# Graph attention on one core: where VectorE's register loads stand in a step

## What was changed

Each of the three sets of loads moves one step ahead, and off the head of the step: the four slots stand behind the product L926, the one number behind the weighing L882, the four block numbers behind the reduction L940. The first step's numbers are loaded ahead of the loop. In a draining step the block numbers of the next step are loaded behind the weighing.

```diff
             def draining_step(n):
 
-                blocks = blocks_of(EngineType.DVE, dve, n - LAG - 1)
+                blocks = seen["blocks"]
                 weigh(n)
+                load_blocks(n + 1)
                 if starts_batch(n):
...
+            seen = {"blocks": None, "places": None, "need": None}
+
+            def load_places(n):
+                if live(n):
+                    seen["places"] = numbers(EngineType.DVE, dve, n, 2 * GI, 3 * GI, 0, TR - 1)
+
+            def load_need(n):
+                if live(n):
+                    dve.wait_ge(rec_in[n // GB % BR], 16 * (n // GB // BR + 1))
+                    seen["need"] = V.value_load(rec[0:1, n // GB % BR, n % GB, GI:GI + 1], min_val=KNOWN + 1, max_val=NTG + KNOWN + GI)
+
+            def load_blocks(n):
+                if live(n - LAG - 1):
+                    seen["blocks"] = blocks_of(EngineType.DVE, dve, n - LAG - 1)
+
             def step(n):
                 j = n // GB
                 here = live(n)
-                blocks = blocks_of(EngineType.DVE, dve, n - LAG - 1) if live(n - LAG - 1) else None
+                blocks, places, need = seen["blocks"], seen["places"], seen["need"]
                 if here:
-                    places = numbers(EngineType.DVE, dve, n, 2 * GI, 3 * GI, 0, TR - 1)
-                    need = V.value_load(rec[0:1, j % BR, n % GB, GI:GI + 1], min_val=KNOWN + 1, max_val=NTG + KNOWN + GI)
                     dve.wait_ge(e_ps, n + 1)
...
                                     p_qd[:].rearrange("e (i h c) -> e i h c", i=GI, h=H), ALU.mult).then_inc(prod_done, 1)
+                load_places(n + 1)
                 add_item(n, 2 - 2 * late, blocks)
                 weigh(n)
+                load_need(n + 1)
                 if late:
                     add_item(n, 1, blocks)
...
                 if late:
                     add_item(n, 3, blocks)
+                load_blocks(n + 1)
                 softmax(n, 2)
 
             dve.wait_ge(setup, 9)
+            load_places(0)
+            load_need(0)
```

## The computation

```python
h = relu(layernorm(x))
q, k, v = ((h @ W + b).reshape(n, H, C) for W, b in ((Wq, bq), (Wk, bk), (Wv, bv)))
e = (edge_attr @ We).reshape(-1, H, C)
alpha = einsum('ehc,ehc->eh', q[dst], k[src] + e) / sqrt(C)
ex = exp(alpha - segment_max(alpha, dst)[dst])
alpha = ex / (segment_sum(ex, dst)[dst] + 1e-16)
agg = segment_sum((v[src] + e) * alpha[:, :, None], dst)
out = agg.reshape(n, HID) + (h @ Wskip + bskip)
g = gelu(gelu(out @ W1 + b1) @ W2 + b2)
result = x + out + g
```

## Baseline

| | |
|---|---|
| time, median of 3 runs | 2431.54 us (2431.27 to 2431.63) |
| the profiled execution: its own time, span | 2429.75 us, 2428.0 us |
| PE busy | 1911.3 us (79%) |
| DVE busy | 1984.1 us (82%) |
| ACT busy | 1649.2 us (68%) |
| POOL busy | 1573.8 us (65%) |
| mean granted TensorE clock | 0.979 of full speed |

### Profiler output for the unedited kernel

How to read it: one execution, slowest core, us unless ns; L and a number is a source line. 1 busy time by engine, 2 the same in 40 slices (tenths; PEclk the granted TensorE clock), 3 DMA queues, 4 the chain that set the end, 5 groups by cost and what they waited for, 6 DMA issues and landing times. The chain is left out here.

```text
span 2428.0 us, 64204 instructions
## 1 busy us (share of the span) xinstructions
PE 1911.3 (79%) x14040; PEld 1574.0 (65%) x14040; DVE 1984.1 (82%) x5692; ACT 1649.2 (68%) x5236; POOL 1573.8 (65%) x1652
## 2 busy tenths in 40 slices
PE   6867777877887777777777777877777777887779
PEld 2346666666776666666666666666666666666644
DVE  7858888888888888888888888888888888888866
ACT  4546776777777767676777777777677777776636
POOL 4237777766767666676666776767767766677314
PEclk9989999999999999999999999999999999999979
DMA  8856444444444444444444444444444444444228
GB/s 214 242 171 182 121 118 122 118 113 112 117 110 116 108 113 113 105 117 113 109 112 111 115 115 110 116 110 115 112 111 115 112 115 112 111 112 114 62 76 244
DMA packets 406228, 299.31 MB, mean 123 GB/s; under 512 B 266444, under 2 KB 354374, under 8 KB 405744
## 3 DMA queue, kind: packets, MB, share of 16 engines
q0 software_dynamic: 76912, 211.15, 30.6%
q1 hardware_dynamic: 328960, 84.17, 15.6%
HBM read 265.21 MB, written 33.65 MB: 123 GB/s over the span
## 5 line engine op out<-in xcount | busy, mean ns | idle before, releaser
L785 POOL DMA_INDIRECT tkv<-kv_rows,sidx x1564 | 1491.8, 954 | 630.2 <-issue 485.3
L911 DVE TENSOR_TENSOR sums<-tkv,p_e 128x256 f32<-128x256 f32 x1664 | 588.6, 416 | 302.4 <-DMA tkv<-kv_rows,sidx 165.8
L1081 PE MATMUL p_qd<-qt,st 128*128 x3328 | 490.7, 292 | 78.2 <-DVE sums L926 77.0
L970 ACT ACTIVATE onehot<-iota_f,ndl 128x128 f32<-128x128 f32 x1664 | 526.4, 389 | 9.3 <-DMA ndl<-item_nodes 9.2
L811 DVE TENSOR_TENSOR acc<-acc,p_ag 128x132 f32 x1640 | 463.1, 282 | 65.3 <-DVE acc L811 13.6
L1081 PEld LDWEIGHTS p_qd<-qt,st 128*128 128x128 f32 x3328 | 414.8, 195 | 151.3 <-issue 146.8
L1067 PE MATMUL p_e<-we,at 128*128 128x128 f32 x832 | 193.6, 315 | 358.5 <-DVE sums L911 358.2
L1104 PE MATMUL p_ag<-wv,onehot 128*128 128x132 f32 x3280 | 458.6, 281 | 21.0 <-DVE acc L811 14.9
L1104 PEld LDWEIGHTS p_ag<-wv,onehot 128*128 128x128 f32 x3280 | 411.8, 193 | 33.2 <-DVE acc L811 25.2
L1067 PEld LDWEIGHTS p_e<-we,at 128*128 128x128 f32 x832 | 125.0, 189 | 444.9 <-issue 256.6
L998 ACT ACTIVATE wv<-sums,ex 128x33 f32<-128x33 f32 x1664 | 394.6, 313 | 11.0 <-issue 11.0
(11 more groups left out here) (168 smaller groups left out, 1294.6 us busy)
## 6 DMA issues: line engine op xcount, KB each, us to landing
tkv<-kv_rows,sidx POOLq DMA_INDIRECT x1564
araw<-in_edge_attr_dram SPq DMA_DIRECT2D x384, 64.0 KB
kv_rows<-nodes SPq DMA_DIRECT2D x13, 896.0 KB, 4.4
skip<-skip_rows SPq DMA_DIRECT2D x24, 256.0 KB, 3.3
x<-in_x_dram SPq DMA_DIRECT2D x24, 256.0 KB, 3.6
out_dram<-res SPq DMA_DIRECT2D x24, 256.0 KB, 2.6
skip_rows<-nodes SPq DMA_DIRECT2D x13, 448.0 KB, 5.5
xs<-in_x_dram SPq DMA_DIRECT2D x29, 128.0 KB, 3.3
```

Of the source, the lines that this page charges most:

```text
L785: nc.gpsimd.indirect_dma_start(out=tkv[:, t % TR, :], out_offset=None, in_=kv_dram, in_offset=bass.IndirectOffsetOnAxis(ap=sidx[:, j % SR, ...
L911: last = V.tensor_tensor(sums[:, k:v + 1:v - k, i, :, 0:C], tkv[:, bass.ds(places[i], 1), :].rearrange("e a (t h c) -> e (a t) h c", t=2, ...
L970: last = S.activation(onehot[:, slot, i, :], iota_f[:], ACT.Square, bias=ndl[:, j % 2, t:t + 1])
L1081: last = T.matmul(p_qd[:, i * P:(i + 1) * P], st[:, i, :], qt[:, bass.ds(blocks[i], 1), :].rearrange("p a d -> p (a d)"), start=True, stop ...
```

## Measured

New time over old: 0.934, so faster.

| | before | after |
|---|---|---|
| time, median | 2431.4 us | 2270.84 us (2269.77 to 2271.91) |
| ratio | | 0.934 (95% interval 0.9324 to 0.9357) |
| the profiled execution: its own time, span | 2429.75 us, 2428.0 us | 2269.9 us, 2268.1 us |
| PE, DVE, ACT, POOL busy | 79, 82, 68, 65% | 84, 88, 73, 70% |
| mean granted TensorE clock | 0.979 | 0.983 |

The account below looks back on a forecast made before the run. The prediction took VectorE as pacing the edge stage before the change and GpSimd's gathers as bounding the gain: 2431.5 - 113 = 2318 us, plus 14 us for remaining stalls, gave 2332 us, range 2308 to 2385.

Parts of the forecast that it names:

- VectorE sets the pace, and the idle time named after the gathers is no wait for them: Edge stage before the change: VectorE idles 302.4 us before L911, more than half labelled as gathers, a label the prediction disbelieved.
- Nine loads of about 0.15 us, four of them 0.6 us: Register loads ahead of L911: nine estimated at 1.2 to 1.4 us from a 1.33 us gap, four at about 0.6 us.
- the 230 us predicted: VectorE's possible saving in the edge stage: 0.55 us in each of 416 steps, before other engines take much back.
- A load makes the engine drain, and three places open three gaps: Slower case on VectorE: three gaps instead of one, 0.1 us more a step, 2475 us; slower given chance 0.05.
- GpSimd takes the gain back after 113 us: GpSimd's stalls for L911: of 144.6 us, 31 us is fixed part, so only about 113 us can be given up.
- another 14 us were kept back: Allowance for stalls that remain after the change: 14 us added to 2318 us, giving 2332 us.
- GpSimd is the limit after the change: GpSimd's gathers occupy 2122 us at 0.95 + 0.30 us each whatever VectorE does; TensorE is not the first limit.

## Afterwards

### Why the time fell further than predicted

The main cause of the measured outcome: VectorE's queue had a chain of register loads and register operations, with no gap over 0.2 us in it, ahead of the first addition of each step (L911), 0.34 + 0.34 + 0.32 us of loads, 0.19 + 0.02 us of operations and what lies between them, 1.7 us in nine of ten steps looked at. In one of them it began 0.4 us before the reduction ahead of it started, and the addition started 0.65 us after that reduction had ended, the engine idle in between. Splitting the chain hides its pieces beside operations of 0.56 to 0.68 us. With the slots' load moved alone the kernel took 2283.5 us, with the gather count's alone 2272.0 us, with all three 2270.8 us, from 2431.4 us. So one break in the chain is enough for nearly all of it, as the next limit is then reached: GpSimd's gathers, 1564 at 0.963 + 0.306 us, 1984.5 us. Where the chain keeps its place the gain stays away: with the four block numbers' load moved alone, to just ahead of the other two in most steps, the kernel took 2388.0 us.

Point by point, for what was predicted (2332 us, a gain of 99 us):

- *VectorE sets the pace, and the idle time named after the gathers is no wait for them.* Right. With gathers of half the rows the kernel before took 2425.5 us, 0.18% less, and the idle time before the first addition stayed at 300 us.
- *Nine loads of about 0.15 us, four of them 0.6 us.* Wrong. A set of four numbers is one load of 0.34 us, the single number 0.32 us with 0.21 us of operations behind it. The queue's records in the trace before said so; the prediction had divided a gap of the engine by a count taken from the code. The conclusion stood all the same, as every piece fits behind its operation: VectorE's idle time before the first addition fell by 201 us against the 230 us predicted. But 84 of the 101 us that are left stand as waits for the gathers, by then the limit, so the 201 us does not measure what the loads had cost.
- *A load makes the engine drain, and three places open three gaps* (the way to the slower side). Refuted: in the step looked at no load waits until the engine has drained; each starts about 0.1 us before the operation that stands ahead of it in the program. Its price had something in it: a gap of 0.07 us did open behind the weighing, and more idle time before the sums' addition (L811) and less overlap cost VectorE some 38 us, 0.09 us a step, which does not show in the time because GpSimd is the limit. (0.1 us in each of 416 steps gives 2473 us, not 2475.)
- *GpSimd takes the gain back after 113 us.* The mechanism was right; the step that failed is the size of this term, put at 99 us in the end and measured at some 159 us. It was wrong in three parts. First, 113 us counted only the waits that were named after the addition, 144.6 us less 0.30 us for each of 105. Its own figures said more: 1564 gathers at 0.95 + 0.30 us are 1955 us of the 2122 us counted, and leave 167 us of waits. Measured, GpSimd's whole idle time was 630.2 us and is 478.5 us; some 39 us of waits stood under "issue", whose mean was 0.333 us before and 0.306 us after. With the gathers 14 us dearer after the change, their span fell by 137.7 us, so 25 us were missing. Second, the gain was taken as GpSimd's alone. Before, VectorE was behind and the ring full, so it had 32.7 us to go when the last gather started, some six steps of 5.1 us, as many as the 24 slots of the ring hold; after, it has 11.4 us, which gives 21 us more. Third, another 14 us were kept back for waits that would remain, and none did. 99 + 25 + 21 + 14 = 159 us, the measured 160.6 us but for 1 to 2 us.
- *GpSimd is the limit after the change.* Right. With gathers of half the rows, 63.6 us cheaper in sum, the kernel after took 2202.7 us, 68 us less. The same saving in the kernel before brought 4 us. TensorE still waits 192 us for the first addition after the change and is no limit.

Not settled is why the blocks' load moved alone (2388.0 us) left one step in eight unchanged in which a scan stands between its new place and the head, and why a gather took 0.969 us on average with the slots' load moved alone, and 0.963 us with all three.

### What to carry to other kernels

Look at the records of an engine's own queue when its idle time has no believable releaser: register loads and register operations that stand in a row are a chain of their own, and one of them put behind a long operation, a step early, can bring the kernel to its next limit, as it did here. Bound the gain by the engine that waits: take all of its idle time less the fixed part of each operation, not the row with the fitting name, and add the backlog that is worked off after that engine has ended. A releaser's name can be tested by making the named work cheaper: here the time stayed and GpSimd's own waits grew by what was saved, so the name was wrong. And when one load is moved alone, place decides: behind a long operation it brought 145 us and more, just ahead of the others 41 us.

### What the runs showed of the hardware

- A load of four numbers into VectorE's registers took 0.34 us in its queue, of one number 0.32 us, the register operations and the assert behind it 0.19 and 0.02 us. The Trainium skill, in "DMA: Bandwidth & Descriptors", section "Latency and other measured facts", gives a floor of about 600 ns for a `tensor_load`; the loads here took 0.34 us in the median and 0.60 us at the longest, and the measurement decides.
- VectorE's queue ran ahead of the engine: the first load started 0.4 us before the start of the reduction that precedes it in the program, and in another step 0.6 us before that of a scan that precedes it (1247.0 and 1247.63 us).
- A gather's time on GpSimd hardly depends on its rows: 0.954 us for 128 rows and 0.914 us with 64 in the kernel before, while the mean rate between 400 and 2000 us fell from some 113 to 65 GB/s and the packets of its queue from 76912 to 52272. The Trainium skill, in "Perfetto Trace Analysis", section "DMA Instruction — SWDGE (GPSIMD)", says that the profiler ends such an instruction when the descriptors are written, not when the data has moved. The rates agree: what is paid on GpSimd is not the moving of bytes. By the packets most of it does not go with their number either.
- A fill of one element between two gathers took 0.09 us, but the next gather began 1.21 us behind it, where 0.30 us lie between two gathers.
